# Gate splitting moved from VectorE to GpSimd, and a sixth first layer ahead of the first second layer, in a gated attention and expert block on eight cores

### Which function is being tuned?

```python
x = x + tanh(g_xattn) * align(ctx_1024, layernorm(x))   # DTW alignment, 32 batches of 128 tokens x 256
X = layernorm(x)
shared = silu(X @ sW1 + sb1) @ sW2 + sb2
logits = einsum('btd,ed->bte', X, routing_W) + expert_bias          # E = 8 experts
activation = sqrt(softplus(logits))
top_vals, top_idx = top_k(activation, 2)
combine = sum(one_hot(top_idx, 8) * top_vals[..., None], axis=-2)   # the gates
hdn = silu(einsum('nd,edh->enh', X, rW1) + rb1)                     # h = 128
y = einsum('enh,ehd->end', hdn, rW2) + rb2
x = x + tanh(g_ffn) * (shared + einsum('ne,end->nd', combine, y))
```

### Which lines change?

GpSimd takes the root ahead of the first low half, not behind it. The parts of the gates are made on GpSimd behind the third low half, as five operations in a chain of their own semaphore, with a buffer `res2` for the second remainder; VectorE made them between the sixth `normalised` and the second `gathered`. GpSimd waits for the gates ahead of its second low half. On VectorE `normalised(3)` and `normalised(4)` stand behind the gates, and `normalised(5)` is in the loop. On TensorE `hidden(5)` stands ahead of `second(0)`, and each later first layer stands one second layer earlier; the transposes wait for the parts on the new semaphore.

```diff
--- before.py
+++ after.py
@@ -200,6 +200,7 @@
         usum = sb("usum", [P, B, E])
         uerr = sb("uerr", [P, B, E])
         res = sb("res", [P, B, E])
+        res2 = sb("res2", [P, B, E])
         cf = sb("cf", [P, B, NB], BF16)
         cfb = cf[:, :, 0:6 * E].rearrange("p k (b e) -> p k b e", e=E)
         cfT = sb("cfT", [NB, TOK], BF16)
@@ -247,7 +248,7 @@
             "low_r", "mask_r", "al", "x1_r", "st2_r", "mv2_r", "ve2", "rs2"))
         lg_ps, lg_r, spa, above_r, chain, sort_r, pw, rt, cfT_ps, cfT_r = (sem(n) for n in (
             "lg_ps", "lg_r", "spa", "above_r", "chain", "sort_r", "pw", "rt", "cfT_ps", "cfT_r"))
-        h_ps, h_r, hs_r, hi2_r, hl_r, y_r, acc_r, o_out = (sem(n) for n in ("h_ps", "h_r", "hs_r", "hi2_r", "hl_r", "y_r", "acc_r", "o_out"))
+        parts_r, h_ps, h_r, hs_r, hi2_r, hl_r, y_r, acc_r, o_out = (sem(n) for n in ("parts_r", "h_ps", "h_r", "hs_r", "hi2_r", "hl_r", "y_r", "acc_r", "o_out"))
 
         block = ctx.enter_context(nc.Block())
 
@@ -467,11 +468,23 @@
                 pool.wait_ge(hs_r, s + 1)
                 low(halves[:, s % 3, 1, :], hsc[:, s % HSC, :], halves[:, s % 3, 0, :]).then_inc(hl_r, 1)
 
-            low_halves(0)
             pool.wait_ge(sort_r, B)
             nc.gpsimd.tensor_tensor(root[:, :, :], sorted_sp[:, :, 0:2].rearrange("p k a -> p a k"), half[:, 0:2 * B].rearrange("p (a k) -> p a k", a=2),
                                     ALU.pow).then_inc(pw, 1)
-            for s in range(1, NE):
+            low_halves(0)
+            pool.wait_ge(rt, 2)
+            low_halves(1)
+            low_halves(2)
+            nc.gpsimd.tensor_copy(cfb[:, :, 2:5, :], gate[:, :, :].unsqueeze(2).to_broadcast([P, B, 3, E])).then_inc(parts_r, 1)
+            pool.wait_ge(parts_r, 1)
+            nc.gpsimd.tensor_tensor(res[:, :, :], gate[:, :, :], cfb[:, :, 2, :], ALU.subtract).then_inc(parts_r, 1)
+            pool.wait_ge(parts_r, 2)
+            nc.gpsimd.tensor_copy(cfb[:, :, 1:6:4, :], res[:, :, :].unsqueeze(2).to_broadcast([P, B, 2, E])).then_inc(parts_r, 1)
+            pool.wait_ge(parts_r, 3)
+            nc.gpsimd.tensor_tensor(res2[:, :, :], res[:, :, :], cfb[:, :, 1, :], ALU.subtract).then_inc(parts_r, 1)
+            pool.wait_ge(parts_r, 4)
+            nc.gpsimd.tensor_copy(cfb[:, :, 0, :], res2[:, :, :]).then_inc(parts_r, 1)
+            for s in range(3, NE):
                 low_halves(s)
 
         @block.scalar
@@ -996,6 +1009,7 @@
             hidden(2)
             hidden(3)
             hidden(4)
+            hidden(HOLD)
             pe.wait_ge(w2l_r, 2)
 
             def second(s):
@@ -1028,13 +1042,13 @@
             for s in range(NE):
                 second(s)
                 if s == 2:
-                    pe.wait_ge(rt, 5)
+                    pe.wait_ge(parts_r, 5)
                     pe.wait_ge(pre_r, 5)
                     for k in range(B):
                         mm = nc.tensor.transpose(pC[:, S * k:S * k + S], cf[:, k, :], identb[:, :])
                     mm.then_inc(cfT_ps, 1)
-                if s + HOLD < NE:
-                    hidden(s + HOLD)
+                if s + HOLD + 1 < NE:
+                    hidden(s + HOLD + 1)
 
         @block.vector
         def _(dve):
@@ -1364,8 +1378,6 @@
                                          ALU.is_ge))
             link(nc.vector.tensor_tensor(oh2[:, :, :], oh2[:, :, :], oh[:, :, :], ALU.subtract))
             normalised(2)
-            normalised(3)
-            normalised(4)
             dve.wait_ge(pw, 1)
             nc.vector.tensor_tensor(oh[:, :, :], oh[:, :, :], root[:, 0, :].unsqueeze(2).to_broadcast([P, B, E]), ALU.mult).then_inc(chain, 1)
             link(nc.vector.tensor_tensor(oh2[:, :, :], oh2[:, :, :], root[:, 1, :].unsqueeze(2).to_broadcast([P, B, E]),
@@ -1387,16 +1399,9 @@
                     nc.vector.scalar_tensor_tensor(out=xt[:, k, :], in0=pY[s][k], scalar=gate_of, in1=xt[:, k, :], op0=ALU.mult,
                                                    op1=ALU.add).then_inc(acc_r, 1)
 
-            gathered(0)
-            normalised(5)
-            nc.vector.tensor_copy(cfb[:, :, 2:5, :], gate[:, :, :].unsqueeze(2).to_broadcast([P, B, 3, E])).then_inc(rt, 1)
-            dve.wait_ge(rt, 3)
-            link(nc.vector.tensor_tensor(res[:, :, :], gate[:, :, :], cfb[:, :, 2, :], ALU.subtract))
-            nc.vector.tensor_copy(cfb[:, :, 1:6:4, :], res[:, :, :].unsqueeze(2).to_broadcast([P, B, 2, E])).then_inc(rt, 1)
-            dve.wait_ge(rt, 4)
-            link(nc.vector.tensor_tensor(res[:, :, :], res[:, :, :], cfb[:, :, 1, :], ALU.subtract))
-            nc.vector.tensor_copy(cfb[:, :, 0, :], res[:, :, :]).then_inc(rt, 1)
-            for s in range(1, NE):
+            normalised(3)
+            normalised(4)
+            for s in range(NE):
                 gathered(s)
                 if s + HOLD < NE:
                     normalised(s + HOLD)
```

### What did one profiled run look like?

How to read it: one execution, slowest core, us unless ns; L and a number is a source line. 1 busy time by engine, 2 the same in 40 slices (tenths; PEclk the granted TensorE clock), 3 DMA queues, 4 the chain that set the end, 5 groups by cost and what they waited for, 6 DMA issues and landing times.

```text
span 112.2 us, 2179 instructions; the slowest of 8 cores (110.3 to 112.2 us)
## 1 busy us (share of the span) xinstructions
PE 83.9 (75%) x574; PEld 61.1 (54%) x574; DVE 94.1 (84%) x578; ACT 64.3 (57%) x124; POOL 39.3 (35%) x74
## 2 busy tenths in 40 slices
PE   3989933039979977683559888498998975999960
PEld 3779933018946644352348776495643643656730
DVE  5777770499999999999999988758599999996991
ACT  0837659770925368999991000035399896696500
POOL 7686009600038500034000396100205847043700
PEclk9999997555589999997555899959999999999999
DMA  2979334885000000000000000000000000000005
GB/s 71 233 207 283 48 50 58 53 226 194 3 3 0 3 0 0 3 6 0 3 9 1 0 0 0 6 0 0 0 0 0 6 3 0 0 0 0 0 0 187
DMA packets 9199, 4.64 MB, mean 41 GB/s; under 512 B 4090, under 2 KB 9156, under 8 KB 9188
## 3 DMA queue, kind: packets, MB, share of 16 engines
q1 hardware_dynamic: 7700, 3.53, 14.2%
q10 hardware_dynamic: 1392, 0.85, 2.5%
q0 software_dynamic: 96, 0.14, 0.9%
HBM read 3.70 MB, written 0.79 MB: 40 GB/s over the span
## 4 chain that ended last, share of the span: by engine, by line
DVE 51%; PE 24%; issue 10%; DMA 9%; POOL 1%; SPq 1%; DVEq 1%; ACT 1%; POOLq 0%
DVE arena L1173 10%; PE bank L967 10%; DVE arena L1184 8%; PE bank L1019 8%; DMA Dall<-lane_rows 5%; DVE junk L1253 5%; DVE arena L1181 5%; DMA xt<-x 4%; DVE DF L1155 4%; DVE xt L1387 4%; DVE LF L1160 4%; PE bank L737 2%; DVE junk L1266 1%; DVE code L1219 1%; PE bank L945 1%
## 5 line engine op out<-in xcount | busy, mean ns | idle before, releaser
L1181 DVE TENSOR_TENSOR_SCAN arena<-arena,Dall 128x33 f32<-128x33 f32 x70 | 15.4, 220 | 5.0 <-DMA Dall<-lane_rows 5.0
L862 PE MATMUL bank<-DF,gather 128*128 128x128 f16 x64 | 11.5, 242 | 10.4 <-DVE LF L1160 10.4
L1019 PE MATMUL bank<-w,Dall 128*128 128x256 f16 x108 | 14.0, 273 | 2.6 <-DVE xt L1387 2.1
L397 POOL TENSOR_TENSOR Dall<-turned,Dall 128x512 f16<-128x512 f32 x9 | 10.4, 1161 | 15.4 <-ACT turned L710 15.4
L862 PEld LDWEIGHTS bank<-DF,gather 128*128 128x128 f16 x64 | 6.9, 109 | 14.5 <-DVE DF L1155 12.6
L737 PE MATMUL bank<-ident,ones 128*128 128x128 f32 x60 | 13.0, 377 | 2.1 <-POOL ones L357 1.8
L1173 DVE TENSOR_TENSOR arena<-arena 128x32 f32<-128x32 f32 x70 | 14.3, 204 | 0.0
L1019 PEld LDWEIGHTS bank<-w,Dall 128*128 128x128 f16 x108 | 9.6, 98 | 6.9 <-DVE xt L1387 2.8
L737 PEld LDWEIGHTS bank<-ident,ones 128*128 128x128 f32 x60 | 11.7, 279 | 2.7 <-POOL ones L357 1.8
L1387 DVE SCALAR_TENSOR_TENSOR xt<-bank,gout,xt 128x256 f32<-128x256 f32 x32 | 13.0, 476 | 0.1
L967 PE MATMUL bank<-xT,w 128*128 128x512 f16 x54 | 12.7, 380 | 0.3 <-ACT xT L505 0.3
(11 more groups left out here) (264 smaller groups left out, 202.7 us busy)
## 6 DMA issues: line engine op xcount, KB each, us to landing
w1f<-L_ffn_rW SPq DMA_DIRECT2D x2, 512.0 KB, 6.7
w2f<-L_ffn_rW SPq DMA_DIRECT2D x1, 1024.0 KB, 7.4
xt<-x SPq DMA_DIRECT2D x4, 128.0 KB, 4.0
ct<-ctx ACTq DMA_DIRECT2D x4, 128.0 KB, 4.4
out<-xt SPq DMA_DIRECT2D x2, 128.0 KB, 1.7
out<-xt ACTq DMA_DIRECT2D x2, 128.0 KB, 1.8
lane_rows<-dist SPq DMA_DIRECT2D x3, 64.0 KB, 1.9
w1f<-L_ffn_sW SPq DMA_DIRECT2D x1, 128.0 KB, 4.8
```

The source lines that it names most:

```text
L397: return nc.gpsimd.tensor_tensor(o, whole, high, ALU.subtract)
L862: mm = nc.tensor.matmul(pFlags[:, :, W * q:W * q + W], gather[:, kind, q, lanes_of], flags[:, rows, :], start=(n == 2 and kind == 0), stop ...
L1019: mm = nc.tensor.matmul(pY[s][k], halves[:, s % 3, a, S * k:S * k + S], w2[:, b, expert[s], :], start=(k % 2 == 0 and (a, b) == (0, 0)), s ...
L1181: nc.vector.tensor_tensor_scan(R[:, t + 1, :], M[:, t, :], Dall[:, t, :], BIG, ALU.min, ALU.add).then_inc(costs, 1)
```

### What were the times without the change?

| What | Value |
|---|---|
| Time, median of 3 runs | 114.88 us (114.3 to 115.61) |
| Profiled execution, its own time | 115.09 us |
| Span of the slowest core of it | 112.2 us (all cores 110.3 to 112.2) |
| VectorE (DVE) busy | 94.1 us, 84% |
| TensorE matmul (PE) busy | 83.9 us, 75% |
| ScalarE (ACT) busy | 64.3 us, 57% |
| GpSimd (POOL) busy | 39.3 us, 35% |

### What happened to the run time?

The edit saved 2.7% of the run time.

The kernel after the change took 111.56 us (median, 111.34 to 111.88) against 114.84 us before on the same chip. The ratio is 0.9732, 95% interval 0.9687 to 0.9777, so 2.7% faster, or 3.3 us by the medians. The forecast was 113.2 us, between 112.2 and 114.6 us; the direction held and the size did not.

The account below looks back on a forecast made before the run. VectorE was taken as the bound: gates near 88.7 us, 18.9 us of work and 0.5 us of waits end at 108.1 us, 1.7 us earlier than 109.87. So 114.88 - 1.7 = 113.2 us, between 112.2 and 114.6 us.

Parts of the forecast that it names:

- VectorE bounds the stage: Where the change acts, behind the gates, VectorE was said to bound the kernel, adding nine experts and scaling first layers.
- ScalarE is not the limit: ScalarE was said not to limit the kernel, since it had 2.04 us of idle time at 96.3 us.
- The parts stand for 1.83 us of VectorE's path: Between the sixth scaled first layer (92.22 us) and the second expert's adds (94.05 us), removing the parts saves VectorE 1.83 us.
- The gates end near 88.7 us on the clock of the kernel before: With the root two microseconds earlier, the gates were estimated to end near 88.7 us, against 89.86 us before.
- VectorE's 18.9 us of work plus 0.5 us of waits behind the gates: From 88.7 us, 9 x 1.65 + 6 x 0.68 us of work plus waits around the shared expert end at 108.1 us.
- The sixth first layer gives TensorE work while it waits for the first low half: On TensorE, the sixth first layer was said to fill the wait for the first low half; no size given.
- The early root puts the first low half off by 0.6 us: On GpSimd, the root taken earlier was said to delay the first low half by about 0.6 us.
- GpSimd pays 0.4 us for each part and the fourth low half slips by a microsecond: Five small operations cost GpSimd about 2 us; the fourth low half slips about a microsecond, hidden by the buffered layers.
- The way to the slower side: Parts at 1.5 us each on GpSimd starve VectorE from 97 to 100 us: 116.3 us; slower by over 1%, chance 0.07.

### Why was the prediction right in direction and too small?

The main cause of the measured gain: TensorE no longer stands idle while it waits for the first low half and for VectorE's adds. For each expert TensorE multiplies a first and a second layer, VectorE scales the first one's result (a scaling), and GpSimd makes its low half; VectorE then adds the second one's result to the output in four adds, which free the banks for TensorE. Before the change TensorE was idle for 0.49 us ahead of the first second layer, for 0.80 us until the first expert's adds freed a bank, and for 1.29 us until the second expert's adds did. Those stood on VectorE behind the five small operations that split the gates into parts. Between the first scaling of a first layer and the last sixteen adds that was 2.58 us, and 0.05 us after. The stretch from that scaling to the last add became 2.98 us shorter (27.69 to 24.71 us), with the whole kernel at 0.9732 of its time (0.9687 to 0.9777).

The change has three parts: the parts of the gates made on GpSimd, TensorE's order (the sixth first layer ahead of the first second layer), and the early root together with two scalings behind the gates. Which one is worth how much depends on what the others have already done. Put into the kernel before one at a time, the parts on GpSimd gave 1.46 us, the early root with the scalings 1.33 us and TensorE's order 1.04 us, 3.83 us together and more than all of it. Taken out of the kernel after one at a time they cost 0.61, 0.23 and 1.06 us. The parts and TensorE's order alone gave 2.75 of the 2.98 us.

The step of the prediction that failed is its sum, VectorE's own work and 0.5 us of waits. It put the last add at 108.1 us on the clock of the kernel before, 1.8 us earlier by its own numbers (it wrote 1.7 us). By the stretch the last add came at 106.9 us on that clock (82.17 + 24.72 us). Of the 1.2 us between, 0.9 us is the sum behind the gates and 0.3 us the end of the gates. Behind the sum stands the mechanism: it took VectorE as the limit of the whole stage and gave no price to TensorE's idle time, and there the prediction was wrong too. Point by point:

- **VectorE bounds the stage (wrong as a statement on the whole stage).** In the stretch, the chain that ended last before the change goes along TensorE to 90.1 us, makes a detour over VectorE's adds and the parts to 95 us, and returns to TensorE. TensorE's order alone, which takes no operation from VectorE, made the stretch 1.04 us shorter. After the change the chain stays on TensorE to 102.3 us, and only then goes over to VectorE's last sixteen adds, which began at 100.83 us and take 6.35 us in all the kernels.
- **ScalarE is not the limit (right, by little).** The chain never passes through it in the stretch, before or after. But between the first scaling and the last sixteen adds it is now busy for 17.60 of 18.37 us, so it stands close behind TensorE.
- **The parts stand for 1.83 us of VectorE's path (right as a gap, wrong as a fixed price).** From the end of the sixth scaling to the second expert's adds it was 1.83 us, or 1.91 us from the start of the first part, but only about 1.0 us of it is work. In the kernel before, one conversion took 1.09 us, because a low half of GpSimd ran beside it. With the parts on VectorE and the root early the same conversion took 0.20 us, and all five 1.02 us. With nothing but the parts moved the stretch became 1.46 us shorter.
- **The gates end near 88.7 us on the clock of the kernel before (0.3 us too late).** They ended 6.23 us behind the first scaling against 7.69 us before, which is 88.40 us on that clock. The reason given, that nothing delayed VectorE ahead of the gates, does not hold. The root ended at 88.09 us, but the next operation of the gates began only at 88.59 us, behind the scalings, and took 0.67 us instead of 0.18 us because a low half ran beside it.
- **VectorE's 18.9 us of work plus 0.5 us of waits behind the gates (the term that failed most, by 0.9 us).** From the end of the gates to the last add it was 18.49 us, not 19.4 us. The waits for TensorE were not too dear: they were 0.31 and 0.31 us. That the 0.5 us came so near was in part luck, since no reason was given for taking less than the 1.13 us of the kernel before. The mistake is in adding up busy durations. Four adds are shown as 1.65 us, but the next operation begins 1.57 us behind their start (91.96 to 93.53 us); a scaling is shown as 0.68 us, and the next adds begin 0.59 us behind its start. Over nine and six of them the overlaps came to about 1.1 us (18.93 + 0.62 - 18.49); nothing overlaps at a wait. The end before, 109.87 us, had been read from the trace and holds no such excess. So a sum by durations was set against a measured end. Sums by the same durations on both sides would have been 9 x 1.65 + 4 x 0.68 + 1.83 + 1.13 (the waits before) = 20.5 us against 19.4 us, and with 1.16 us for the gates a gain of 2.3 us. That is closer to 2.98 us. Of the 0.7 us still missing 0.3 us is the gates, and 0.4 us comes from the sum for the kernel before, which is only 0.5 us above what its trace shows (20.01 us from the gates to the last add) and not 0.9 us.
- **The sixth first layer gives TensorE work while it waits for the first low half (right, and not priced).** No number for it stood in the sum. With the order undone in the kernel after, 0.94 us of idle time stood ahead of the first second layer, and the stretch was 1.06 us longer.
- **The early root puts the first low half off by 0.6 us (0.45 us).** It ended 4.76 us behind the first scaling, against 4.31 us. This has a cost: with only the early root and the two scalings moved, TensorE's idle time ahead of the first second layer grew from 0.49 to 0.94 us. It paid because the gates came 1.46 us earlier and the parts no longer met a low half. How much of that is the root's and how much the scalings' was not tried.
- **GpSimd pays 0.4 us for each part and the fourth low half slips by a microsecond (too dear).** They took 0.22 to 0.27 us, 1.5 us in all, and the fourth low half began 0.24 us later behind the first scaling (10.54 against 10.30 us). The way to the slower side, parts at 1.5 us each that starve VectorE, had no sign in the trace.

### What carries over to other kernels?

When two engines hand work to each other through a few buffers, look at the idle gaps of each in the stretch and at what ends them, not at which one has the larger busy share: here VectorE, busy for 84% of the span, led the chain in this stretch only from 90 to 95 us and in the last adds, and the gain was TensorE's idle time. A gap alone does not name its cause; what did was a kernel with only TensorE's order changed, 1.04 us shorter with VectorE's operations as they were. Price a change as a difference, with both sides summed by the same rule, or by the distance between starts in the timeline, since busy durations of back to back operations overlap. Savings that fill the same gap do not add up: the early root with the scalings gave 1.33 us alone and was worth 0.23 us on top of the others, while TensorE's order gave 1.04 us alone and 1.06 us on top, though it filled other gaps each time (0.49 and 0.55 us alone, 0.94 us on top).

### What did the runs show of the hardware?

Some small VectorE operations whose operands all lie in SBUF stood still while a low half of GpSimd ran, and ended with it. The timeline of the kernel before and then of the kernel after shows a comparison, a product with the root, a conversion and a difference of 32 to 64 elements per partition:

```profile
85.32 1.16 POOL L397 TENSOR_TENSOR Dall<-turned,Dall 128x512 f16<-128x512 f32 x1 [5.93 <-ACT turned L710]
85.72 0.80 DVE L1363 TENSOR_TENSOR oh<-eq,sorted_key 128x32 f32<-128x32 f32 x1
...
88.05 1.17 POOL L397 TENSOR_TENSOR Dall<-turned,Dall 128x512 f16<-128x512 f32 x1
...
88.59 0.67 DVE L1370 TENSOR_TENSOR oh<-oh,root 128x32 f32<-128x32 f32 x1
...
92.47 1.16 POOL L397 TENSOR_TENSOR Dall<-turned,Dall 128x512 f16<-128x512 f32 x1 [1.48 <-ACT turned L710]
92.61 1.09 DVE L1395 CAST cf<-res 128x64 bf16<-128x64 f32 x1
```

```profile
86.01 0.19 DVE L1377 TENSOR_TENSOR oh<-eq,sorted_key 128x32 f32<-128x32 f32 x1
86.01 1.21 POOL L398 TENSOR_TENSOR Dall<-turned,Dall 128x512 f16<-128x512 f32 x1
...
86.23 1.03 DVE L1379 TENSOR_TENSOR oh<-oh 128x32 f32<-128x32 f32 x1
```

The comparison took 0.80 us beside a low half and 0.19 us when it began with it; the product took 0.67 us against 0.18 us; the conversion took 1.09 us against 0.20 us; the difference, 0.19 us before, took 1.03 us and ended at 87.26 us, with the low half's end at 87.22 us. The scalings and adds, with one operand in PSUM, kept their 0.68 and 0.48 us beside low halves. The Trainium skill, page "SBUF — State Buffer", section "Who interferes with whom", says that a VectorE instruction with two SBUF inputs contends with a GpSimd instruction that reads SBUF, and so does one in a two-port mode, and that the later one blocks until the first has finished. For the low halves this trace agrees, though it does not show in which mode the conversion ran, which has one input. For the root it does not agree: the root ran on GpSimd from 84.41 to 86.06 us, and four VectorE operations on SBUF inputs inside it took 0.18 to 0.19 us each, as they do alone. Why the root leaves them free was not tried, and GpSimd's spans in the profile are rough.

These stalls also explain part of why the savings do not add up: with only the early root and the scalings moved, the parts stayed on VectorE but fell into a time without a low half, and cost it 1.03 us and not 1.91 us.
